# Row sums for a query mask: 128x128 weights and two columns, or 64x64 weights and one column in two turns

### What does this kernel compute?

```python
for i in range(NBLOCKS):
    x = _layernorm(seq, ln1_g[i], ln1_b[i])
    q = x
    ...
    # in the attention, with queries = x
    query_mask = jnp.sign(jnp.abs(jnp.sum(queries, -1)))
    attn = attn * query_mask[:, None, :, None]
    out = jnp.einsum('bhqk,bhkd->bhqd', attn, V)
...
return seq_emb @ out_item_emb.T
```

### What was edited?

A call of the sums did eight products: 128 tokens of `xT` over all 128 partitions are the weights, and two columns of `halves` (1/64 in one half of the partitions each) stream through. Now a call does half of a pair's 32 products: 64 features by 64 tokens are the weights, and one column of 1/64 streams. The first turn (slot 0) writes features of half o to output partitions of the same half, the second (slot 1) to the other half. In the program the second turn of pair 0 stands behind the second half of the hidden layer, that of pair 1 behind the transpose of pair 0's attention. VectorE waits for both turns. The buffer `halves` and the four copies that filled it are gone.

```diff
-            for c in range(4):
-                prep(dve.tensor_copy(halves[:, c:c + 1], mean_m[:, D * (c % 2):D * (c % 2) + 1]))
...
-                dve.wait_ge(p_xs[p], i + 1)
+                dve.wait_ge(p_xs[p], 2 * i + 2)
...
-            def front_sums(i, p):
-
-                pe.wait_ge(s_xT[p], i + 1)
-                free(pe, "sums", i, p)
-                for e in range(2):
-                    for j in range(J):
-                        c = T * e + 2 * j
-                        last = mm(sums(p)[:, c:c + 2], xT[:, 2 * p + e, P * j:P * j + P], halves[:, e:e + 2])
+            def front_sums(i, p, slot):
+
+                if slot == 0:
+                    pe.wait_ge(s_xT[p], i + 1)
+                    free(pe, "sums", i, p)
+                else:
+                    pe.wait_ge(p_xs[p], 2 * i + 1)
+                for j in range(J):
+                    for e in range(2):
+                        for o in range(2):
+                            s = o ^ slot
+                            a, c = D * o, T * e + 2 * j + (o ^ e)
+                            last = mm(sums(p)[D * s:D * s + D, c:c + 1],
+                                      xT[a:a + D, 2 * p + e, P * j + D * s:P * j + D * s + D], mean_m[a:a + D, a:a + 1])
                 last.then_inc(p_xs[p], 1)
...
                 if 0 <= n < STEPS:
-                    front_sums(n, 0)
+                    front_sums(n, 0, 0)
                 if 0 <= n - 1 < STEPS:
                     back_hidden(n - 1, 1)
+                if 0 <= n < STEPS:
+                    front_sums(n, 0, 1)
                 if 1 <= n - 4 <= STEPS:
                     product(n - 4, 11)
                 if 0 <= n - 1 < STEPS:
                     back_out(n - 1, 0)
                 if 0 <= n < STEPS:
-                    front_sums(n, 1)
+                    front_sums(n, 1, 0)
                     front_turn(n, 0)
+                    front_sums(n, 1, 1)
```

More of the change, by code:

```diff
@@ L74, in build @@
         bvr = sb("bvr", [P, D])
-        halves = sb("halves", [P, 4])
         bv3 = sb("bv3", [P, 3, D], BF16)
```

### What did one profiled run look like?

How to read it: one execution, slowest core, us unless ns; L and a number is a source line. 1 busy time by engine, 2 the same in 40 slices (tenths; PEclk the granted TensorE clock), 3 DMA queues, 4 the chain that set the end, 5 groups by cost and what they waited for, 6 DMA issues and landing times.

```text
span 567.3 us, 15773 instructions
## 1 busy us (share of the span) xinstructions
PE 453.5 (80%) x6536; PEld 275.7 (49%) x6552; DVE 386.1 (68%) x986; ACT 325.3 (57%) x405; POOL 276.4 (49%) x262
## 2 busy tenths in 40 slices
PE   0013848799799789699999999799999999999683
PEld 0012447557556646565665466445654564434331
DVE  2635475789999899899789589488994666623100
ACT  0000612465755674575379658477796578787674
POOL 5777777787747787777778557710000000000000
PEclk9999965699998999989599999799999899999888
DMA  5757888866748747342259969973144146488698
GB/s 125 26 26 91 32 78 28 80 72 33 79 44 55 81 25 79 26 27 25 25 65 164 191 134 108 87 163 144 46 169 183 62 164 256 182 328 333 272 401 330
DMA packets 29110, 68.60 MB, mean 121 GB/s; under 512 B 8016, under 2 KB 11856, under 8 KB 29040
## 3 DMA queue, kind: packets, MB, share of 16 engines
q0 software_dynamic: 8192, 8.40, 36.0%
q1 hardware_dynamic: 20848, 59.19, 27.4%
HBM read 16.37 MB, written 51.20 MB: 119 GB/s over the span
## 4 chain that ended last, share of the span: by engine, by line
PE 39%; DMA 5%; DVE 5%; ACT 5%; issue 3%; ACTq 0%; DVEq 0%
PE dbl L1102 32%; PE dbl L1107 6%; DMA scores_out<-ost 5%; ACT ost L1004 3%; ACT FT L993 1%; DVE seq L538 0%; DVE zq L597 0%; DVE seq L535 0%; DVE offs L546 0%; DVE st L612 0%; DVE st L560 0%; DVE fin L736 0%; DVE fin L740 0%; DVE fin L738 0%; ACT KT L860 0%
## 5 line engine op out<-in xcount | busy, mean ns | idle before, releaser
L384 POOL DMA_INDIRECT emb<-item_emb,idx x256 | 274.8, 1074 | 95.0 <-issue 91.9
L1004 ACT ACTIVATE ost<-dbl 128x1000 f32<-128x1000 f32 x100 | 99.1, 1003 | 34.4 <-PE dbl L1102 27.1
L1102 PE MATMUL dbl<-items,FT 64*128 64x500 f32 x400 | 108.4, 638 | 10.1 <-ACT FT L993 4.5
L1107 PE MATMUL dbl<-ident,seq 128*128 128x128 f32 x256 | 38.0, 296 | 50.0 <-DVE seq L472 48.7
L1107 PEld LDWEIGHTS dbl<-ident,seq 128*128 128x128 f32 x256 | 30.8, 152 | 60.0 <-issue 37.4
L1102 PEld LDWEIGHTS dbl<-items,FT 64*128 64x128 f32 x400 | 34.3, 191 | 49.3 <-issue 40.6
L860 ACT ACTIVATE seqT<-dbl 128x1024 f32<-128x1024 f32 x16 | 16.4, 1024 | 52.8 <-PE dbl L1107 52.5
L1102 PEld LDWEIGHTS dbl<-halves,xT 128*128 128x128 f32 x256 | 35.5, 222 | 17.4 <-issue 17.2
L860 ACT ACTIVATE KT<-dbl,vec 128x1024 f32<-128x1024 f32 x32 | 35.4, 1109 | 11.9 <-PE dbl L1102 11.9
L466 DVE TENSOR_TENSOR seq<-emb,pos 128x1024 f32<-128x1024 f32 x16 | 19.5, 1221 | 32.8 <-DMA emb<-item_emb,idx 32.8
L1102 PE MATMUL dbl<-halves,xT 128*128 128x2 f32 x256 | 36.7, 274 | 3.3 <-DVE st L552 2.3
(11 more groups left out here) (168 smaller groups left out, 858.8 us busy)
## 6 DMA issues: line engine op xcount, KB each, us to landing
scores_out<-ost SPq DMA_DIRECT2D x100, 500.0 KB, 3.7
items<-items_t SPq DMA_DIRECT2D x25, 250.0 KB
emb<-item_emb,idx POOLq DMA_INDIRECT x256
zq<-tri_c SPq DMA_DIRECT2D x1, 384.0 KB, 3.3
wbd<-weights SPq DMA_DIRECT2D x2, 160.0 KB, 3.9
diag<-diag_c SPq DMA_DIRECT2D x1, 256.0 KB, 3.5
KT<-ids_tok SPq DMA_DIRECT2D x1, 128.0 KB, 2.1
KT<-ids_last SPq DMA_DIRECT2D x2, 64.0 KB, 2.5
```

The source lines that it names most:

```text
L384: pool.indirect_dma_start(out=emb[:, u, D * t:D * t + D], out_offset=None, in_=item_emb, in_offset=bass.IndirectOffsetOnAxis(ap=idx[:, col ...
L1004: act.activation(ost[:, q % OUTS, :, :], home["L", j][:, :].rearrange("p (h n) -> p h n", h=2)[:, :, 0:NB], ACT.Copy).then_inc(l_out, 1)
L1102: return pe.matmul(o, l, r, start=start, stop=True, skip_group_check=True)
L1107: last = pe.transpose(bank[:, P * j:P * j + P], src[:, P * j:P * j + P], ident[:, :])
```

### How long did it take before?

| | |
|---|---|
| time, median of 3 runs (lowest, highest) | 568.62 us (566.08, 568.94) |
| the profiled execution: time, span | 569.12 us, 567.3 us |
| granted TensorE clock, mean | 0.93 |
| TensorE busy, its weight loads busy | 453.5 us (80%), 275.7 us (49%) |
| VectorE, ScalarE, GpSimd busy | 386.1, 325.3, 276.4 us |
| the sums' matmul records, weight loads | 256 with 36.7 us, 256 with 35.5 us |

### Did it help?

The edit cost 0.71% of the run time.

The changed kernel took 572.45 us (median of 20 runs, 567.36 to 579.23) against 568.99 us (20 runs, 561.81 to 572.93) for the kernel before: a ratio of 1.0071, 95% interval 1.0045 to 1.0097. The ratios leave out executions more than 1.5% above the fastest of their kernel, six of the changed kernel's twelve in the second series, and so are not the quotients of the medians, which take in all. The profiled execution after took 576.11 us, 3.7 us above its median, so its span says less than its stretches do. The granted TensorE clock was 0.931 in it, against 0.930 in that of the kernel before, so the clock does not make the difference of the two.

The account below looks back on a forecast made before the run. TensorE sets the pace where the change acts, with eight of sixteen sums calls on the path: 1.87 us replaces 1.88 us a call, the late mask costs perhaps 1 us, an earlier transpose returns tenths; 568.8 us, range 562.0 to 573.0.

Parts of the forecast that it names:

- the likeliest case: Whole kernel: a time within 0.5% of the kernel before, chance 0.42; 0.30 for faster, 0.28 for slower.
- The price of the new sums: TensorE's calls of the sums: two turns take 1.87 us, against 1.88 us for the old call; 2.08 us at 65 ns.
- The rival of 16 ns a record: Sums on TensorE: two turns take 1.04 us, 0.84 us less a call, giving 562 us; faster by over 0.5%: chance 0.30.
- The late mask: First pair's mask, read by VectorE: ready about 1 us later; slack in late steps, so perhaps 1 us in all.
- The further instructions: TensorE's program: 1,536 more instructions may add a stall; no size given.
- the last term of the sum, the stalls: TensorE: a stall may be added by the 1,536 more instructions; no size given.

Follow-up runs that it names:

- the second series: The changed kernel unaltered, timed again beside the kernel before on a chip of its own: 570.10 us against 570.98 us, ratio 0.9949 (0.9896 to 1.0001).
- the third series: The changed kernel unaltered, timed once more beside the kernel before on one chip: 568.91 us against 572.09 us, ratio 0.9975 (0.9939 to 1.0011).

### Why was the prediction right or wrong?

The forecast was no change that counts, 568.8 us in a range of 562.0 to 573.0. The median on record, 572.45 us, lies in the range, but its ratio of 1.0071 (1.0045 to 1.0097) is slower by more than the 0.5% of the likeliest case. So by the result on record the forecast was wrong. As far as the later runs and traces show, its sum of costs was right, in part because two small terms of about a microsecond cancel, and the record is what has to be explained.

**The main cause of the measured 0.7% is the spread between series of runs; a cost of the change of that size is not borne out.** Timed twice more beside the kernel before, the changed kernel gave 0.9949 (0.9896 to 1.0001) and 0.9975 (0.9939 to 1.0011). The three differences of the medians are +3.5, -0.9 and -3.2 us, -0.2 us on the mean. A program that was the kernel before to the last loaded packet of instructions (added no-ops had fallen out) measured 1.0055 (1.0016 to 1.0094), another copy of it on the same chip 1.0014, and the medians of these two lie 3.8 us apart. An interval of one series does not hold what changes from one series to the next. Two things stay open: three series that differ so much do not exclude a cost of some tenths of a per cent, and the chip of the first series is not on record, so an effect that one chip alone shows is not excluded.

**The price of the new sums was right to 4%, and slightly too high where it counts.** The forecast was: only two quarters of the array work at once, a quarter needs half the 117 ns of a 128-column load, so a turn takes 0.94 us, two 1.87 us, and the old call's 1.88 us are spent again. Measured: 0.97 and 0.98 us for a turn by itself, and less for one between two halves of the hidden layer, where 30 of the 32 records start in 0.80 us. The stage from the hidden layer to the attention's products, with two calls in it, went from 10.84 to 10.52 us in the sixth step, at a granted clock of 1.00 in both: 0.16 us less a call. If the eight calls on the path all save as much, that is 1.3 us, 0.2% of the time, which no series here resolves. The rival of 16 ns a record, which would have given 562 us, is refuted: 32 records in 0.97 us are 30 ns each. Per record in a quarter that is 61 ns, between the 58 ns of half a wide weight load and the 65 ns of the attention's products, so which of the two sets the price is not shown. The Trainium skill, TensorEngine Tiling (Array Packing), Instruction Overhead, says that a product with one column has the same latency as one with sixty; the trace agrees in kind, 61 ns a record in a quarter with one column and 65 ns with 64.

**The late mask was right, in kind and in size.** The forecast allowed 1 us in all. In the sixth step VectorE waits 0.60 us for the second turn and the normalisation ends 0.73 us later in the stage than before, but the transpose that needs it has 1.06 us of slack, and TensorE does not wait. In the seventh step TensorE waits 0.98 us for VectorE's delayed work (0.97 us in the third series; in the second this step ran at a granted clock of 0.86 and cannot be compared). Three profiles of the kernel before have no such wait, with the old products and the mask made late alone it is 1.36 us, and with the read of the sums moved behind the normalisation it is gone. This microsecond and the 1.3 us that the products may save are of one size, and no series resolves either: with the read moved the kernel took 569.23 us and the changed kernel beside it 568.91 us, with the mask made late alone the ratio was 1.0029 (0.9985 to 1.0073).

**The further instructions are not shown to cost anything.** The forecast said that 1,536 more may add a stall. TensorE's stalls between instructions, from the 262nd us on, come to 11.96 us in the first profile of the changed kernel and 5.90 us in that of before, and this 6.1 us makes up most of the 7.0 us between the two spans. That looks like a cause of the change, and it is one of that execution. The traces show these stalls to be waits for TensorE's instructions, which come in packets of 16,384 bytes; the change has six packets more, so more places where it can stall. But over all profiles the sums are 5.90, 5.19, 11.01 and 6.89 us with the old number of instructions, 7.25 us on the mean, and 11.96, 5.32, 10.67, 4.98, 7.64 and 5.34 us with the new, 7.65 us on the mean. Programs with either number range from 5 to 11 or 12 us. A direct test by no-ops did not come about, so a small effect of the number of instructions, some tenths of a per cent, stays open.

**The step that failed** is the last term of the sum, the stalls: the prediction named it ("may add a stall"), gave it no size and put it at nothing, and its chance of 0.42 for a result within 0.5% (2.8 us) rested on the costs alone. The runs showed stalls of 5 to 12 us an execution, with no change of the program 5.19 us in one and 11.01 us in another, and series of one program whose medians lie 3.8 us apart. In the pair of profiles of the series on record the stalls made 6.1 of the 7.0 us. Whether they also moved the median of that series is not shown, since one execution of it was profiled, and why an instruction packet comes late stays open.

### What carries over to other kernels?

Cutting a full-array product into quarter products saved little here, because only two of the four quarters worked at once: 30 ns a record, against 16 ns for the attention's products with all four. Look for an order in which all four work before counting on the lower price. A wait that is hidden in one step of a loop can stand on the path in the next, so read every step. Before a difference under one per cent is explained, time the changed program again on another occasion, and the unchanged one against itself; one profile of each can differ by as much as the effect, and the longest stall in it may belong to the execution and not to the program. When a wait is taken away, look at what else waits for the same read: the buffer's release can turn it into a longer wait on the other engine.

### What did the runs show of the hardware that was not expected?

TensorE stood still for 0.2 to 6.2 us in the middle of groups of like products, and at one place of the program the stall was 6.18, 0 and 3.99 us in three executions. Each of the 40 stalls from the 262nd us on, in ten profiles, ended 1.2 to 1.6 us after a packet of the instruction queue had landed, and those of one trace stood multiples of 256 records apart, so they are waits for instructions that came late. The Trainium skill, Runtime: NRT & Kernel Launch, Instruction fetch mechanics, says that instructions come in blocks of 16 KiB and that crossing a block's end is mostly hidden. The traces agree: every packet has 16,384 bytes, and from the 262nd us on there are 3 stalls for 28 packets in the kernel before and 6 for 31 in the changed kernel. Where the crossing is not hidden, it cost up to 6.18 us.

Between two copies of one program the profiled spans differed by 11.1 us (562.4 and 573.5 us), of which the stalls made 5.8 us. And no-ops written into TensorE's program left no trace in what was loaded: 53 packets and 0.87 MB, with none of them or with 4,608.
